# Middle stages of a four-layer gated model reordered into small interleaved steps, with one weighted sum moved to ScalarE and TensorE

### Which function is being tuned?

```python
# att0  relative-position attention, 16 heads      ffn0  top-1 of 2 experts, hidden 512, and a shared one
# att1  16x16 attention over the heads of a token  ffn1  top-2 of 6 experts by sigmoid, hidden 128, and a shared one
# att2  mLSTM attention, 4 heads:
log_f = jax.nn.log_sigmoid(fg)
log_d = jnp.where(jnp.tri(s, dtype=bool), (cs - cs.T)[1:, 1:] + ig.T, neg)   # cs: running sum of log_f
m = jnp.max(log_d, axis=-1, keepdims=True); d = jnp.exp(log_d - m)
c = q @ (k.T / jnp.sqrt(dh)) * d
h = c / (jnp.maximum(jnp.sum(c, -1, keepdims=True), jnp.exp(-m)) + eps) @ v
# ffn2  top-2 of 8 experts, hidden 256
# att3  retention, 16 heads with decay, head norm, a SiLU gate and an output projection
# moe0..moe3  four layers: z = sum over the top-2 of 4 experts of w_e * (z + gelu(LN(z) @ w1_e) @ w2_e + b2_e), hidden 512
# ffn1, per expert e:  y += w_e * ((silu(x @ ew1[e].T) * (x @ ew3[e].T)) @ ew2[e].T)
```

### What was edited?

The list of steps becomes one of small steps (`u3`: one gate and one up matmul of a feed-forward; `off2`, `diag4`, `ret1`: parts of a retention body; `n0` to `n3`: parts of a norm), and `middle` lays those of att2 and att3 of both halves between those of the feed-forwards. The second half's retention body stands inside the first layer, moe0 of half 0. Any ring may now take over a bank from another. In ffn1 the shared expert is matmulled into one bank that stays open; ScalarE scales each other expert's output into `part1`, and PE adds it to the bank by a matmul with the identity. In att2 the two sequences of a half lie on separate partitions, so that gate operations are 256 wide instead of 512 and there is one scan instead of two; the causal mask is added by PE in bf16, and ScalarE takes the exponent with the token term as its bias, instead of VectorE's additions (L1842, L1844) and an exponent of their results.

```diff
+def ffn_steps(name, hf, beside):
+
+    C = CHUNKS[name]
+    out = []
+    for k in range(EXPERTS[name] * C):
+        e = k // C
+        out += [(f"u{k}", name, hf)]
+        if e and k % C == C - 1:
+            out += [(f"y{e - 1}", name, hf)]
+        if name == "ffn1" and e >= 3:
+            out += [(f"z{e - 2}", name, hf)]
+        out += beside.get(k, [])
+    out += [(f"y{EXPERTS[name] - 1}", name, hf)]
+    if name == "ffn1":
+        out += of(name, hf, f"z{E1 - 1} z{E1}")
+    return out + [("last", name, hf)]
...
+def quad(k, hf):
+
+    out = of("att3", hf, f"off{k} diag{2 * k} diag{2 * k + 1}")
+    if k:
+        out += of("att3", hf, f"ret{k - 1}")
+    if k and k % 2 == 0:
+        out += of("att3", hf, f"tok{k // 2 - 1}")
     return out
...
...
+def middle():
+
+    a1, b1 = (lambda w: of("ffn1", 0, w)), (lambda w: of("ffn1", 1, w))
+    a2, b2 = (lambda w: of("att2", 0, w)), (lambda w: of("att2", 1, w))
+    a3, b3 = (lambda w: of("att3", 0, w)), (lambda w: of("att3", 1, w))
+    fa, fb = (lambda w: of("ffn2", 0, w)), (lambda w: of("ffn2", 1, w))
+    out = ffn_steps("ffn1", 1, {0: a1("n0"), 1: a1("n1"), 2: a1("n2"), 3: a1("n3") + a2("hx"), 4: a2("hg flog g0 g1"),
+                                5: a2("g2 g3"), 6: a2("g4 g5")})
+    out += a2("em cols rows0 rows1 sc0g0") + b1("n0 n1") + a2("sc1g0") + b1("n2") + a2("rows2 val0g0") + b1("n3")
+    out += a2("rows3 val1g0") + b2("hx") + a2("sc0g1 out0 mv0") + b2("hg flog g0 g1") + a2("sc1g1") + b2("g2 g3")
+    out += a2("val0g1 val1g1") + b2("g4 g5") + a2("out1 mv1 m0") + b2("em cols rows0 rows1")
+    out += a2("m1 m2 m3 m4 m5 n0 n1") + b2("rows2 rows3 sc0g0") + a2("n2 n3") + b2("sc1g0") + fa("hx hl")
+    out += ffn_steps("ffn2", 0, {
+        0: fa("t0"), 1: b2("val0g0") + fa("t1"), 2: b2("val1g0") + fa("t2"), 3: b2("sc0g1"), 4: b2("sc1g1"),
+        5: b2("out0 mv0 val0g1"), 6: b2("val1g1") + a3("k"), 8: b2("out1 mv1 m0"), 9: b2("m1 m2") + a3("v"),
+        10: b2("m3 m4"), 11: b2("m5 n0"), 12: b2("n1 n2"), 13: b2("n3"), 14: fb("hx"), 15: fb("hl t0")})
+    out += ffn_steps("ffn2", 1, {
+        0: fb("t1") + fa("n0 n1"), 1: fb("t2") + fa("n2"), 2: fa("n3"), 3: a3("hx"), 4: a3("hq"), 5: a3("hg gate"),
+        9: quad(0, 0) + quad(1, 0), 10: quad(2, 0), 11: quad(3, 0), 12: quad(4, 0) + quad(5, 0), 13: quad(6, 0),
+        14: quad(7, 0), 15: a3("ret7 tok3")})
+    out += a3("rn0 rn1") + fb("n0 n1 n2") + a3("rn2 rn3") + fb("n3") + a3("rn4 rn5") + b3("hx k hq v")
+    out += a3("rn6 rn7 px pl p0 p1 p2 p3 p4 p5 p6 p7 p8 p9") + b3("hg gate") + of("moe0", 0, "head")
+    return out
+
+
+def layers():
+
+    b3 = lambda w: of("att3", 1, w)
+    beside = {2: quad(0, 1), 3: quad(1, 1), 4: quad(2, 1), 5: quad(3, 1), 6: quad(4, 1), 7: quad(5, 1), 8: quad(6, 1),
+              9: quad(7, 1), 10: b3("ret7 tok3"), 11: b3("rn0 rn1 rn2 rn3 rn4 rn5"), 12: b3("rn6 rn7"), 13: b3("px"),
+              14: b3("pl p0 p1 p2 p3"), 15: b3("p4 p5 p6 p7 p8 p9")}
+    out = moe_steps("moe0", 0, None, beside) + of("moe0", 1, "head") + of("moe0", 0, "tail")
+    segments = [(f"moe{l}", hf) for l in range(L3) for hf in range(2)] + [None]
...
+                if name == "ffn1" and part[0] == "y" and part != "y0":
+
+                    e = int(part[1:])
+                    turn = at["o", "y", e]
+                    g = FFN1_ORDER[e]
+                    if e == 1:
+                        act.wait_ge(comb1_ready, hf + 1)
+                    if hf and e == 1:
+                        act.wait_ge(sum_filled, 1)
+                    if e > 2:
+                        act.wait_ge(part_used, (E1 - 1) * hf + e - 2)
+                    act.wait_ge(out_filled, turn.filled)
+                    for t in range(T):
+                        last = act.activation(part1[e % 2][:, t, :], BANK[turn.bank][:, t * D:(t + 1) * D], ACT.Copy,
+                                              scale=combs[hf][:, t * E1 + g:t * E1 + g + 1])
+                    last.then_inc(out_drained, 1)
+
...
+                    act.wait_ge(dve_drained, at["d", "cols"].drained)
+                    for st in range(2):
+                        turn = at["a", "rows", h, st]
+                        act.wait_ge(act_filled, turn.filled)
+                        w = S - P * st
+                        for b in range(NB):
+                            last = act.activation(decay[h][:, b, 0:S] if st == 0 else decay[h][:, b, S:S + P],
+                                                  BANK[turn.bank][:, w * b:w * (b + 1)], ACT.Exp,
+                                                  bias=a_tok[hf][:, st, MH * b + h:MH * b + h + 1])
...
+                    if part[0] == "z":
+                        e = int(part[1:])
+                        pe.wait_ge(out_drained, at["o", "y", e].drained)
+                        last = mm(BANK[at["c", "sum"].bank], ident, part1[e % 2], start=False, stop=(e == E1))
+                        last.then_inc(sum_filled if e == E1 else part_used, 1)
...
+                if name == "att2" and part[:4] == "rows":
+                    h = int(part[4])
                     sel = few("sel", MH * P).rearrange("p (h m) -> p h m", h=MH)
...
+                    two = [bank(at["a", "rows", h, st]) for st in range(2)]
+                    mm(two[0][:, :], sel[:, h, :], negrun[hf][:, :, :], start=True)
+                    mm(two[1][:, 0:2 * P], sel[:, h, :], negrun[hf][:, :, P:S], start=True)
+                    for st in range(2):
+                        w = S - P * st
+                        for b in range(NB):
+
+                            last = mm(two[st][:, w * b:w * b + P], ident16, mask16, start=False, stop=True)
+                        last.then_inc(act_filled, 1)
...
+                if name == "ffn1" and part == "last":
+                    turn = at["c", "sum"]
+                    dve.wait_ge(sum_filled, turn.filled)
+                    residual(name, hf, BANK[turn.bank].rearrange("p (t d) -> p t d", t=T)).then_inc(sum_drained, 1)
+                    dve.wait_ge(sum_drained, turn.drained)
...
```

More of the change, by code:

```diff
@@ new lines, in of, with moe_steps @@
+def of(name, hf, words):
+    return [(w, name, hf) for w in words.split()]
+def moe_steps(name, hf, after=None, beside={}):
+    out = []
+    for k in range(L3 * F0):
+        e, c = divmod(k, F0)
+        out += [(f"h{e}{c}", name, hf)]
+        if (e, c) == (0, 3):
+            out += of(name, hf, "ct")
+        if (e, c) == (1, 1):
+            out += of(name, hf, "bias xe2")
+        if (e, c) == (1, 3):
+            out += of(name, hf, "xe3 y0") + (of(*after, "head") if after else [])
+        if (e, c) == (2, 0) and after and after[0] != "moe0":
+            out += of(*after, "lg")
+        if (e, c) == (2, 3):
+            out += (of(*after, "wt") if after and after[0] != "moe0" else []) + of(name, hf, "y1")
+        if (e, c) == (3, 3):
+            out += of(name, hf, "y2")
+        out += beside.get(k, [])
+    return out + of(name, hf, "y3 last")
@@ new lines, in layers @@
+def layers():
[5 more added lines that the diff above has]
+    segments = [(f"moe{l}", hf) for l in range(L3) for hf in range(2)] + [None]
+    for k in range(1, 2 * L3):
+        if k > 1:
+            out += of(*segments[k - 1], "tail")
+        out += moe_steps(*segments[k], segments[k + 1])
+    return out
@@ L224, in plan @@
[L224 to L250, removed]
@@ new lines, in plan @@
+        if name == "att2":
+            if part == "hx":
+                use("a", "xt")
+            if part == "hg":
+                use("d", "gates")
+            if part == "cols":
+                use("d", "cols")
+            if part[:4] == "rows":
+                use("a", "rows", int(part[4:]), 0), use("a", "rows", int(part[4:]), 1)
+            if part[:2] == "sc":
+                for h in range(2):
+                    use("d", "scores", 2 * int(part[4]) + h, int(part[2]))
+            if part[:5] == "val0g":
+                use("s", "outT", int(part[5]))
+            if part[:3] == "out":
+                use("o", "out", int(part[3]))
@@ new lines, in plan @@
+        if name == "att3":
+            if part == "k":
+                use("d", "k"), use("d", "ks")
+            if part == "v":
+                use("a", "v")
+            if part == "hx":
+                use("a", "xt")
+            if part == "hq":
+                use("d", "q"), use("d", "qs")
+            if part == "hg":
+                use("d", "gate")
+            if part[:3] == "off":
+                use("a", "off", int(part[3:]))
+            if part[:4] == "diag":
+                use("d", "diag", int(part[4:]))
+            if part[:3] == "ret" and int(part[3:]) % 2 == 0:
+                use("s", "outT", int(part[3:]) // 2)
+            if part[:3] == "tok":
+                use("o", "out", int(part[3:]))
+            if part == "px":
+                use("a", "yt")
+            if part == "pl":
+                use("d", "proj")
@@ L264, in plan @@
         if name[:3] == "moe":
```

(195 more changed lines are left out.)

768 lines of the change are left out of this document (274 added, 494 removed), and 16 rows, old and new, of tables (out, special).

### What does the profiler show before the change?

The page is one execution under the profiler, slowest core; times in us unless marked ns, Lnnn a source line. Parts: engine busy times, 40 slices in busy tenths (PEclk is TensorE's granted clock), DMA queues, the critical chain, the costliest instruction groups (busy, mean ns, idle before and its releaser), DMA issues.

```text
span 822.9 us, 12118 instructions
## 1 busy us (share of the span) xinstructions
PE 719.6 (87%) x4740; PEld 493.5 (60%) x4740; DVE 455.8 (55%) x1391; ACT 284.2 (35%) x510; POOL 65.9 (8%) x85
## 2 busy tenths in 40 slices
PE   5679898998676868679999988889999999999997
PEld 2667676566334443435665655556667866867776
DVE  5557686267695473655677565566543353353432
ACT  1347675431221432213221222226333343343432
POOL 4200010040420000011000000000000000000000
PEclk9659999999677965557999975559999999999999
DMA  4710030500000003000001102000002001100000
GB/s 135 163 50 2 1 145 3 205 1 0 0 1 0 1 0 154 0 1 1 0 1 34 44 2 76 1 1 2 1 2 98 5 1 45 59 1 1 1 14 14
DMA packets 11863, 26.01 MB, mean 32 GB/s; under 512 B 800, under 2 KB 10272, under 8 KB 10784
## 3 DMA queue, kind: packets, MB, share of 16 engines
q1 hardware_dynamic: 11664, 25.12, 9.5%
q10 hardware_dynamic: 144, 0.13, 0.1%
HBM read 18.32 MB, written 0.52 MB: 23 GB/s over the span
## 4 chain that ended last, share of the span: by engine, by line
PE 56%; DVE 11%; ACT 2%; POOL 2%; issue 2%; DVEq 0%; ACTq 0%
PE bank L844 56%; POOL W_scratch L634 1%; POOL RS L588 1%; DVE arena L1791 1%; DVE X L1410 0%; DVE hidden L1774 0%; ACT XT L670 0%; DVE st L1604 0%; DVE W_scratch L1914 0%; DVE W_scratch L1339 0%; DVE W_scratch L1887 0%; DVE W_scratch L1884 0%; DVE W_scratch L1342 0%; DVE arena L1914 0%; DVE W_scratch L1842 0%
## 5 line engine op out<-in xcount | busy, mean ns | idle before, releaser
L670 ACT ACTIVATE hidden<-bank,small 128x512 f32<-128x512 f32 x154 | 104.9, 687 | 150.6 <-PE bank L844 150.6
L844 PEld LDWEIGHTS bank<-arena,hidden 128*128 128x128 f32 x1024 | 118.5, 192 | 12.0 <-issue 12.0
L844 PE MATMUL bank<-arena 128*128 128x512 f32 x256 | 122.7, 614 | 0.1
L844 PE MATMUL bank<-arena,hidden 128*128 128x128 f32 x1024 | 118.4, 275 | 0.0
L844 PE MATMUL bank<-XT,W_scratch 128*128 128x512 f32 x200 | 104.1, 664 | 1.0 <-DVE W_scratch L1896 0.7
L1980 DVE SCALAR_TENSOR_TENSOR W_scratch<-bank,comb,W_scratch 128x128 f32<-128x128 f32 x128 | 36.1, 344 | 105.5 <-PE bank L844 105.4
L844 PEld LDWEIGHTS bank<-W_scratch,hidden 128*128 128x128 f32 x560 | 69.5, 197 | 23.2 <-issue 22.9
L588 POOL TENSOR_TENSOR RS<-VE,mhalf 128x4 f32<-128x4 f32 (+1 forms) x24 | 28.0, 1165 | 677.8 <-DVE VE L1609 334.9
L670 ACT ACTIVATE gated<-bank 128x512 f32<-128x512 f32 x62 | 36.5, 596 | 118.7 <-PE bank L844 117.8
L844 PE MATMUL bank<-W_scratch,hidden 128*128 128x128 f32 x560 | 70.1, 281 | 7.6 <-DVE hidden L1774 7.5
L844 PEld LDWEIGHTS bank<-arena 128*128 128x128 f32 x256 | 45.9, 194 | 43.4 <-issue 42.1
(11 more groups left out here) (231 smaller groups left out, 969.6 us busy)
## 6 DMA issues: line engine op xcount, KB each, us to landing
arena<-w_dram SPq DMA_DIRECT2D x4, 2048.0 KB, 7.8
W_scratch<-w_dram SPq DMA_DIRECT2D x1, 3072.0 KB, 10.4
q<-hidden SPq DMA_DIRECT2D x12, 128.0 KB
W_scratch<-w_dram SPq DMA_DIRECT2D x1, 1536.0 KB, 6.7
k<-W_scratch SPq DMA_DIRECT2D x12, 128.0 KB
q<-W_scratch SPq DMA_DIRECT2D x12, 128.0 KB
W_scratch<-w_dram SPq DMA_DIRECT2D x1, 1344.0 KB, 9.6
small<-small_dram SPq DMA_DIRECT2D x1, 1312.5 KB, 14.9
```

The costliest lines, as they stand in the source:

```text
L670: act.activation(dst, src, func, **kw).then_inc(act_drained, 1)
L844: return pe.matmul(dst, lhsT, rhs, start=start, stop=stop, is_transpose=turn or None, skip_group_check=True)
```

### How fast was the old version?

| what | value |
|---|---|
| time, median of 3 runs | 826.95 us (821.49 to 828.42) |
| the profiled execution's own time; its span | 824.47 us; 822.9 us |
| TensorE (PE) matmuls busy | 719.6 us, 87% |
| VectorE (DVE) busy | 455.8 us, 55% |
| ScalarE (ACT) busy | 284.2 us, 35% |
| mean granted clock of TensorE over the span | 0.862 of full speed |
| the chain that ended last, by engine | PE 56%, DVE 11%, ACT 2%, POOL 2% |

### What happened to the run time?

Slower: a run takes 1.2% more time than it did.

The changed kernel takes 834.44 us (832.01 to 837.11), the kernel before 824.74 us beside it: ratio 1.0125, 95% interval 1.0092 to 1.0158. It is slower by about 10 us; 762 us were forecast. Where executions of one kernel lie over 1.5% apart, the longer ones are left out of its ratio, which bears here on one run alone, that with the retention stage in the old order.

A forecast was written before the change was run, and what follows sets the result against it. Between 200 and 600 us, waits on short cross-engine chains and the lowered clock were taken as the bound. Gated attention -30, retention about -30, second feed-forward about -7 and +2: altogether about -65, so 762 us, range 730 to 802.

The forecast's parts named there:

- The retention stage's 45 us over its work lose about 30: its norm and projection remain a chain before the layers, with little beside it.: Retention attention, 477 to 598 us: about 76 us of full-clock PE work in 121; about 30 us was to come off.
- PE gets independent matmuls to fill waits and to hold the clock.: Between about 200 and 600 us: attention steps laid between feed-forward matmuls were to fill PE's waits and hold its clock.
- The gated attention shortens from 75 to about 45 us.: Gated-memory attention, 299 to 374 us: about 30 us of full-clock work in 75 us, so 30 us less.
- The second feed-forward gains about 7 in its first half.: 200 to 264 us: 24 weighted sums, 8.2 us, leave VectorE, the busier engine; about 2 us returns in the other half.
- The feared way to slower: Third feed-forward: waiting small steps stop its matmuls, clock 0.96 to 0.6, about 845 us; slower by over 1%: chance 0.06.

### Why was the prediction wrong?

The forecast was 762 us, 65 less than before; the kernel got about 10 us slower. The main cause is where the new order puts the retention's products. With nothing but the retention stage laid out as before, the kernel took 819.39 us instead of 834.44; all four of its times (809.72 to 822.43) lie below the changed kernel's shortest, 832.01.

- **"The retention stage's 45 us over its work lose about 30: its norm and projection remain a chain before the layers, with little beside it."** This step failed. It counted idle time and low clock of the stage as something to win, and did not ask what the stage's matmuls were covering. In the old order the first half's products cover the second half's norm, its projections and the copying of its q and k into place, the second half's products cover the first half's head norm and projection, and moe0 covers the second half's. The new order puts the first half's products into ffn2, where PE was 95% busy at clock 0.96 already, and the second half's into moe0. PE then has 11.47 us of work in the 33.8 us ahead of moe0, and 19.29 in the last 29.3 of moe0's first half. It waits 34.1 us for the retention's gated result and for layer norms of VectorE, where no wait in the kernel before, in the same work, was longer than 2.7 us. What came off between ffn2 and moe0 (73.6 to 33.8 us, 39.8 less) was paid in ffn2 (102.4 to 131.4, 29.0 more, of which some 8 are the gated attention's, as told below) and in moe0's first half (38.4 to 69.3, 30.9 more).
- The 45 us were also read from a stretch, 477 to 598 us, that is not the stage alone: moe0's first half begins in it, at 549.3. In the 73.6 us ahead of that, 60.51 us of PE at clock 0.58 leave about 38 us over the work.
- That the chains weigh more in the new order was measured by leaving out most of the head norm: 10.1 us less in the new order, 3.7 in the old. Taking the second half's products out of moe0, so that moe0 covers the second half's chain, brought 6.4 us. PE was still busy for only 12.28 of the 28.1 us ahead of these products: it waited 11.2 us for the first half's head norm and 5.9 for the second half's norm, and the first half's products, already spent in ffn2, could not stand there.
- **"PE gets independent matmuls to fill waits and to hold the clock."** Right for the clock, and wrong for the waits that the move left behind. Laid between the feed-forwards' matmuls, the retention's f32 products with eight columns of weights took 273 ns each, against 421 in the kernel before, and the mean clock of the span went from 0.862 to 0.892. It gained less than the cover was worth.
- **"The gated attention shortens from 75 to about 45 us."** Mis-sized: from the input of ffn1's second half to ffn2's input the stretch went from 109.8 to 97.8 us, 12.0 less instead of 30, and the clock in its last 61.2 us is still 0.58. Most of that is given back: some of the second half's gated attention now lies in ffn2, which took 110.6 us with the retention left out of it, 8.2 more than before.
- **"The second feed-forward gains about 7 in its first half."** Wrong. The first half ends at 263.4 instead of 263.5 us although VectorE has 7.5 us less to do (37.03 against 44.55). The chain that ended last runs there over GpSimd's products for the other half's attention (9.84 us from 218.99), its scores and softmax, and then PE, which got longer (45.83 us busy against 41.77). With ffn1's weighted sums put back on VectorE the kernel took 835.75 us, the same within the intervals.
- **The feared way to slower**, small steps that hold up the third feed-forward until its clock falls to about 0.6, did not happen: it is at 0.96 in both kernels. Its price of 845 us did not follow from its terms either: 155 us instead of 103, on top of 762, is about 814. The kernel was slower for a reason that the forecast had named as a leftover and not as a risk.

### What carries over to other kernels?

Before matmuls are moved into a gap, ask which serial chain they stand beside now. Independent matmuls are a limited supply, and they belong beside the chains that nothing else can cover, not beside a stage where PE is already 95% busy: here that choice cost about 15 us of 834. Being ahead at one point of the program says little as long as work has been postponed past it; compare at points where the same work is done. A stage's excess over its PE work is not yet a gain: subtract the chain that remains when the stage's own matmuls are gone.

### What did the runs show of the hardware that was not expected?

In these traces the retention's products run near half clock when they stand by themselves (0.58 from 475.7 to 549.3 us in the kernel before), also where PE looks busy. One kernel had the second half's products in one piece, and 20 matmuls whose results nobody reads put ahead of them, so that PE stood at a clock of 1.00 when they began at 517.9 us. It then shows (start:end, length, busy time of PE, PEld, DVE, ACT and POOL, clock, DMA share, GB/s):

```profile
518.00:522.00 4.00, 3.00 (x56) 2.28 (x56) 3.86 (x13) 2.20 (x4) 0.00 (x0) 1.00 0.00 0
522.00:526.00 4.00, 2.33 (x31) 1.46 (x32) 2.46 (x6) 0.60 (x1) 1.01 (x1) 0.66 0.02 4
526.00:546.00 20.00, 18.07 (x215) 12.20 (x213) 10.88 (x33) 4.42 (x8) 1.01 (x1) 0.50 0.00 1
```

The last row has PE busy for 18.07 of 20.00 us at 0.50, which is the lower of its two levels, 1.2 GHz. In the changed kernel the first half's products stand between feed-forward matmuls, among them 128x128 blocks of weights against 512 columns, and the clock of the stretch that holds them is near the upper level, 2.4 GHz:

```profile
453.00:488.20 35.20, 31.63 (x355) 20.73 (x352) 17.54 (x39) 10.39 (x17) 0.00 (x0) 0.95 0.01 2
```

Of one instruction of these products, with the same shape, the traces of the kernel before and of the changed kernel show (count, least, median and longest ns, first and last start):

```profile
L844 PE MATMUL bank<-arena,V x128: 380/421/421, 480.3 to 547.2; 128*8 128x128 f32 x128
```

```profile
L922 PE MATMUL bank<-arena,V x192: 272/273/277, 471.6 to 565.4; 128*8 128x128 f32 x192
```

The Trainium skill, "TensorE: Matmul & The Clock Gate", Part 1, describes two states of this clock, the upper one for a busy engine. The traces agree on the two levels (1.00 and 0.50 in the rows above). On the second point they differ: the stretch with PE busy for 18.07 of 20.00 us had the lower level, and the measurement decides. What about the products goes with the lower level was not separated by these runs.
